# Twelve of a kernel's middle loads joined in pairs, in a ring of six slots instead of five

## The edit

The heads' own tiles go, and the ring has six slots. The two head pieces lie in the sixth slot and the first piece of eight chunks in the fifth. The next 96 chunks are six pieces of sixteen chunks that fill two neighbouring slots each; the four pieces of eight chunks behind them and the nine late pieces stay as they were. A load now waits for the latest piece that lay in any of its slots. The order of chunks, units and adds is the same.

```diff
-SLOTS = 5
+SLOTS = 6
...
+    @property
+    def slots(self):
+        return range(self.slot, self.slot + -(-self.n // SLOT_CHUNKS))
...
-HEAD = [Piece(run_of(("person", 4)), (3, 1), "head_0"), Piece(run_of(("person", 1), ("company", 3)), (1, 3), "head_1")]
-RING = [[(run_of(("person", 8)), FOURS)] for _ in range(11)]
...
+PIECES = [Piece(run_of(("person", 4)), (3, 1), 5), Piece(run_of(("person", 1), ("company", 3)), (1, 3), 5, 4 * CHUNK),
+          Piece(run_of(("person", 8)), FOURS, 4)]
+MIDDLE = run_of(("person", 84), ("company", 16), ("movie", 28))
+LONG = 6
+for _c in range(0, LONG * 2 * SLOT_CHUNKS, 2 * SLOT_CHUNKS):
+    PIECES.append(Piece(MIDDLE[_c:_c + 2 * SLOT_CHUNKS], 2 * FOURS, SLOTS + _c // SLOT_CHUNKS))
+for _c in range(LONG * 2 * SLOT_CHUNKS, len(MIDDLE), SLOT_CHUNKS):
+    PIECES.append(Piece(MIDDLE[_c:_c + SLOT_CHUNKS], FOURS, SLOTS + _c // SLOT_CHUNKS))
+_slot = SLOTS + len(MIDDLE) // SLOT_CHUNKS
+for _splits in (((3, -1, 1, -1),), ((3, -1, 1),), ((3, 2),), ((3, 1), (3,)), ((3,), (2,), (1,), (1,))):
...
-        ring = sb("ring", [P, SLOTS, SLOT_CHUNKS * CHUNK], I32)
-        heads = [sb(f"head_{i}", [P, p.words], I32) for i, p in enumerate(HEAD)]
+        ring = sb("ring", [P, SLOTS * SLOT_CHUNKS * CHUNK], I32)
...
-                before = BEFORE_SLOT.get(i, -1)
-                if before >= 0:
-                    emptied = max(k for k, p in enumerate(PIECES) if p.home == "ring" and p.slot == before)
+                before = [k for k in range(i) if any(slot - SLOTS in PIECES[k].slots for slot in PIECES[i].slots)]
+                if before:
+                    emptied = max(before)
                     sp.wait_ge(products, UNITS_TO[emptied])
                     sp.wait_ge(summed, ADDS_TO[emptied])
```

More of the change, by code:

```diff
@@ L45 @@
     split: tuple
-    home: str
-    slot: int = 0
+    slot: int
     at: int = 0
+    late: bool = False
     @property
@@ L63 @@
 FOURS = (3, -1, 3, -1)
-HEAD = [Piece(run_of(("person", 4)), (3, 1), "head_0"), Piece(run_of(("person", 1), ("company", 3)), (1, 3), "head_1")]
-RING = [[(run_of(("person", 8)), FOURS)] for _ in range(11)]
[L66 to L75, removed]
-    _at = 0
[L77 to L81, removed]
+PIECES = [Piece(run_of(("person", 4)), (3, 1), 5), Piece(run_of(("person", 1), ("company", 3)), (1, 3), 5, 4 * CHUNK),
[8 more added lines that the diff above has]
+for _splits in (((3, -1, 1, -1),), ((3, -1, 1),), ((3, 2),), ((3, 1), (3,)), ((3,), (2,), (1,), (1,))):
+    _at = 0
+    for _split in _splits:
+        PIECES.append(Piece(run_of(("movie", sum(map(abs, _split)))), _split, _slot, _at, True))
+        _at += PIECES[-1].words
+    _slot += 1
 assert {n: sum(p.chunks.count(n) for p in PIECES) for n in BIG} == WHOLE
@@ L103 @@
 for _i, _p in enumerate(PIECES):
-    _late = _p.home == "ring" and _p.slot >= LATE_FROM
     _c = 0
@@ L109 @@
         else:
-            ADDS.append((_i, "late" if _late else _p.chunks[_c], _c, _n, 1 if _i == N_PIECES - 1 else 0))
+            ADDS.append((_i, "late" if _p.late else _p.chunks[_c], _c, _n, 1 if _i == N_PIECES - 1 else 0))
         _c += abs(_n)
@@ L183, in tile_of @@
             p = PIECES[i]
-            if p.home == "ring":
-                return ring[:, p.slot % SLOTS, p.at:p.at + p.words]
-            return heads[i][:]
+            at = p.slot % SLOTS * SLOT_CHUNKS * CHUNK + p.at
+            return ring[:, at:at + p.words]
         def indices(i, c, n):
```

## The computation

```python
def _norm_rows(emb, s):
    mask = s != 0
    safe = jnp.where(mask, s, jnp.ones_like(s))
    return jnp.where(mask[:, None], emb / safe[:, None], emb)

# d, m, c, p, q: float32 of [512 x 12], [512 x 7500], [512 x 32], [512 x 12500], [512 x 2500]
decades = _norm_rows(d @ W_dec, jnp.sum(d, axis=1))
movies = m @ W_mov
decades = _norm_rows(decades, jnp.sum(m, axis=1))
categories = _norm_rows(c @ W_cat, jnp.sum(c, axis=1))
persons = _norm_rows(p @ W_per, jnp.sum(p, axis=1))
companies = _norm_rows(q @ W_com, jnp.sum(q, axis=1))
return jnp.concatenate([decades, movies, categories, persons, companies], axis=1)
```

## Baseline

| what | before |
|---|---|
| time, median of three | 134.95 us |
| the profiled execution's own time; its span | 135.15 us; 133.3 us |
| granted TensorE clock, mean over the span | 0.974 |
| busy: TensorE, VectorE, ScalarE | 112.3, 91.0, 88.3 us |
| bytes moved; mean rate | 52.83 MB; 396 GB/s |
| DMA rate in slices 20 to 25 of 40 (3.33 us each) | 437, 436, 420, 417, 432, 412 GB/s |
| DMA rate in slices 33 to 36 of 40, counted from 0 | 416, 413, 412, 409 GB/s |
| issue to landing, the seventeen pieces of 2304 KB | 21.7 us (median) |
| chain that ended last | DMA 52%, PE 41%, ACT 3%, DVE 1% of the span |

### Its profile

One profiled execution on the slowest core, in us unless ns is written; L12 is line 12 of the kernel. 1 busy time (PEld: TensorE's weight loads), 2 busy tenths in 40 slices (PEclk: granted clock), 3 DMA queues, 4 the chain that ended last, 5 costly groups with the idle time before them and its releaser, 6 DMA issues.

```text
span 133.3 us, 2704 instructions
## 1 busy us (share of the span) xinstructions
PE 112.3 (84%) x1172; PEld 71.8 (54%) x1172; DVE 91.0 (68%) x71; ACT 88.3 (66%) x94; POOL 4.6 (3%) x13
## 2 busy tenths in 40 slices
PE   0089999989798797887978879799799799999990
PEld 0057656646355463454634536366577567866670
DVE  0227199975748558485584855949989998799962
ACT  3285191957759568495685955949659598798920
POOL 8500000000000000000000000000000000000000
PEclk9999959999999999999999999999999999959999
DMA  4999999999999999999999999999999999999802
GB/s 122 404 451 426 409 425 443 437 426 426 420 415 437 443 432 420 420 420 432 437 436 420 417 432 412 437 436 426 415 432 425 429 420 416 413 412 409 329 14 79
DMA packets 4940, 52.83 MB, mean 396 GB/s; under 512 B 561, under 2 KB 1201, under 8 KB 1985
## 3 DMA queue, kind: packets, MB, share of 16 engines
q1 hardware_dynamic: 4784, 52.53, 93.8%
q10 hardware_dynamic: 144, 0.13, 0.3%
HBM read 52.01 MB, written 0.66 MB: 395 GB/s over the span
## 4 chain that ended last, share of the span: by engine, by line
DMA 52%; PE 41%; ACT 3%; DVE 1%; issue 0%; ACTq 0%
DMA ring<-x_piece 48%; PE emb_ps_movie L314 15%; PE emb_ps_person L314 13%; PE movie_sum_ps L326 4%; DMA head<-x_piece 4%; PE emb_ps_company L314 4%; ACT floats L249 3%; PE sum_ps_person L314 3%; PE decade_ps L334 1%; PE category_ps L314 1%; PE sum_ps_company L314 1%; PE decade_ps L326 0%; DVE result_decade L305 0%; DVE inverse L269 0%; DVE is_zero L267 0%
## 5 line engine op out<-in xcount | busy, mean ns | idle before, releaser
L249 ACT CAST floats<-ring 128x1024 f32<-128x1024 int32 (+1 forms) x86 | 81.2, 1012 | 33.3 <-DMA ring<-x_piece 32.7
L292 DVE TENSOR_TENSOR running_person<-running_person,ring 128x1536 f32<-128x1536 f32 x23 | 40.4, 1758 | 22.0 <-DMA ring<-x_piece 20.8
L314 PE MATMUL emb_ps_person<-floats,ring 128*64 128x256 f32 x368 | 45.2, 386 | 8.4 <-ACT floats L249 8.4
L314 PEld LDWEIGHTS emb_ps_person<-floats,ring 128*64 128x64 f32 x368 | 24.9, 138 | 26.9 <-ACT floats L249 16.2
L314 PE MATMUL emb_ps_movie<-floats,ring 128*64 128x256 f32 x232 | 29.2, 399 | 1.4 <-ACT floats L249 1.4
L314 PEld LDWEIGHTS emb_ps_movie<-floats,ring 128*64 128x64 f32 x232 | 16.1, 142 | 9.6 <-ACT floats L249 2.2
L292 DVE TENSOR_TENSOR running_late<-running_late,ring 128x1536 f32<-128x1536 f32 (+2 forms) x13 | 16.5, 1266 | 2.3 <-DMA ring<-x_piece 0.7
L314 PE MATMUL sum_ps_person<-floats,ones 128*64 128x256 f32 (+1 forms) x96 | 14.4, 379 | 0.0
L292 DVE TENSOR_TENSOR running_movie<-running_movie,ring 128x1536 f32<-128x1536 f32 x7 | 12.3, 1759 | 1.1 <-DMA ring<-x_piece 0.5
L314 PE MATMUL emb_ps_person<-floats,head 128*64 128x256 f32 x20 | 4.4, 601 | 7.1 <-ACT floats L249 7.1
L292 DVE TENSOR_TENSOR running_company<-running_company,ring 128x1536 f32<-128x1536 f32 x4 | 7.0, 1758 | 4.1 <-DMA ring<-x_piece 3.8
(11 more groups left out here) (62 smaller groups left out, 41.9 us busy)
## 6 DMA issues: line engine op xcount, KB each, us to landing
ring<-x_piece SPq DMA_DIRECT2D x17, 2304.0 KB, 21.7
ring<-x_piece SPq DMA_DIRECT2D x2, 1440.0 KB, 16.1
head<-x_piece SPq DMA_DIRECT2D x2, 1152.0 KB, 6.9
ring<-x_piece SPq DMA_DIRECT2D x1, 1728.0 KB, 19.0
ring<-x_piece SPq DMA_DIRECT2D x2, 864.0 KB, 13.3
ring<-x_piece SPq DMA_DIRECT2D x1, 1152.0 KB, 12.7
mixed<-x_mixed SPq DMA_DIRECT2D x1, 640.0 KB, 6.7
ring<-x_piece SPq DMA_DIRECT2D x1, 576.0 KB, 13.3
```

The source lines that it names most:

```text
L249: nc.scalar.copy(unit_floats(u)[:, 0:n * BATCH], indices(i, c, n)).then_inc(converted, 1)
L292: nc.vector.tensor_tensor(total, total, indices(i, c, n), ALU.add).then_inc(summed, 1)
L314: last = nc.tensor.matmul(ps[h * FACTORS:(h + 1) * FACTORS, :], w, idx[:, h * HALF:(h + 1) * HALF], start=start, stop=stop)
```

## Measured

Change in run time: +0.68%.

The changed kernel takes 135.53 us, the median of fifteen runs (135.29 to 137.03), against 134.90 us for the kernel before, timed beside it (134.76 to 135.27). The ratio is 1.0068 with a 95% interval of 1.0049 to 1.0087: slower, by 0.63 us.

A forecast was written before the change was run, and what follows sets the result against it. The prediction took the DMA to bound the middle and TensorE's gapless run the tail. From 134.95 us it added 1.8 for the tail and took off 0.6 for longer rows: 136.2 us, range 134.5 to 137.8.

The forecast's parts named there:

- The middle stays bound by the DMA, with a third transfer queued.: Middle: a ring of six keeps the queue filled, the next long piece needing 11 us, so the DMA still bounds it.
- TensorE enters a gapless tail with one piece of eight chunks more, 1.8 us net, of which the earlier landing takes 0.6 off.: Handover after the last long piece: 4.35 us more TensorE work, less about 2.5 us idle, leaves 1.8; longer rows take 0.6.
- the 4.35 us counted: Handover: TensorE's extra piece of eight chunks, counted as 2 x 1.73 us and two direct sums of 0.45.
- 2.2 us of idle time instead of 2.5: Idle time the backlog fills: 0.75 and 0.68 us up to 111.25, about 0.3 in each of four pieces, together about 2.5.
- This tail sets the end.: From the cast of the piece landed at 105.43 us, TensorE runs without a gap to the end; 1.8 us was added there.
- VectorE has little room to catch up either.: Tail: VectorE is busy 20.7 of 22.25 us; no term for it in the sum.
- Longer rows give back 0.6 us.: Six long pieces: longer rows may move a little faster, some 412 against about 426 GB/s; 0.6 us taken back, an estimate.
- the 1.7 us of the forecast's way to a faster kernel: Rates up 2 to 3%, last long piece about 1.7 us earlier, more idle time: end at 134.4 us; chance of faster 0.19.

## Looking back

### Why the forecast had the direction right and the mechanism only in part

The main cause of the measured 0.63 us is VectorE's queue of adds behind the last long transfer, which brings sixteen chunks at one landing. VectorE then has four adds to do instead of two: two more, or 3.78 us at 1.89 us from add to add. In the kernel before, VectorE still waited 1.98, 0.47 and 0.75 us for data behind that landing; with 0.13 us in place of each wait, the usual gap between two adds, that gives back 2.81 us. The landing came 0.32 us earlier (83.16 against 83.48 us). The rest is 0.65 us, and its last add ended 0.69 us later (129.84 against 129.15 us).

Three measurements carry this. Without 48 of TensorE's matmuls (some 1.35 us) the changed kernel still took 135.49 us, and TensorE waited for VectorE. With two of VectorE's reciprocals (1.75 us each) left out as well it took 134.53 us. And from the last long landing to its last add VectorE took 46.68 us, without a wait, in the changed kernel, 46.69 us in the same kernel with the sums of the movies' running blocks three units apart instead of in one stretch, and 46.68 us in the one without those sums; the kernel before took 45.67 us, three waits included.

These runs show that VectorE's queue is enough to hold the end, not that it is the only thing that would. TensorE's tail ends within 0.1 us of it in the changed kernel, and by an estimate it would cost as much: in the kernel before the slow clock had cost TensorE 1.63 us, and its last sums ended only 0.26 us behind the end that VectorE allowed. At the full clock it would have had the difference, 1.37 us, to spare, and of its 2.06 us of delay some 0.7 us is left. The changed kernel with VectorE alone relieved was not run.

*The middle stays bound by the DMA, with a third transfer queued.* Right. The long transfers were worked on from 61.33, 72.25 and 83.16 us, and the last of them was issued 22.84 us before it landed, two periods ahead. The data rate was 427 to 429 GB/s in each stretch of 11 us from 28 to 72 us.

*TensorE enters a gapless tail with one piece of eight chunks more, 1.8 us net, of which the earlier landing takes 0.6 off.* The mechanism is right and the size too small: TensorE's sums stood 2.06 us later, not 1.2. The first eight chunks of the last long piece took 4.62 us (84.31 to 88.93 us) instead of the 4.35 us counted, the landing gave back 0.32 us, and the backlog filled 2.2 us of idle time instead of 2.5: TensorE was 4.29 us late at the second half of that piece (88.93 against 84.64 us) and 2.06 us late at the movies' sums (115.08 against 113.02 us).

*This tail sets the end.* This is the step that failed. In the profile before, TensorE's tail contained a stretch at a granted clock of 0.56 (116.20 to 120.00 us), where sixteen matmuls took 3.41 us instead of 1.78. The forecast took it for granted that this was the floor. It was not: with the movies' sums spread in that way and the clock at 1.00 the kernel before still took 134.86 us, since VectorE's last add ended at 129.13 us, as it had with the slow clock (129.15). Of the 2.06 us, 1.63 (3.41 less 1.78) only took the place of what the slow clock had cost, and TensorE's last sums started 0.37 us later.

*VectorE has little room to catch up either.* It was named and left out of the sum. It is the term that holds the end of the changed kernel, and of the kernel before where the clock does not fall: 0.69 us at its last add, 0.63 us in the time. The chain that ended last had shown none of its adds in the tail, because TensorE at the slow clock ended 0.3 us behind it.

*Longer rows give back 0.6 us.* Mis-sized. Sixteen chunks landed in 10.92 us (61.33 to 72.25) against 2 x 5.49 = 10.98 before; the last long transfer landed 0.32 us earlier, and the sixth long one 0.26 to 0.62 us earlier over the other kernels with at least six. So the 1.7 us of the forecast's way to a faster kernel did not come either. The slower rate of the late pieces was no measure of what longer rows bring in the middle. The Trainium skill, "DMA: Bandwidth & Descriptors", section "Where 436 GB/s comes from", puts the ceiling of the 16 SBUF ports at 435 GB/s. The trace agrees: stretches of 11 us read 425 to 431 GB/s before (28 to 94 us) and 427 to 429 in the changed kernel (28 to 72 us).

So 136.2 us was 0.7 us too high, and that it came so near, with the right sign, is partly luck. TensorE's delay was some 0.9 us larger than the forecast made it, and some 1.4 us of it never reached the time; what did reach it is VectorE's lag, for which the sum had no term.

Open: four of the fifteen runs of the changed kernel took 136.95 to 137.03 us, 1.4 to 1.5 us more. That is near the 1.63 us that a stretch at the slow clock behind the movies' sums would cost in its tail, and none of the seven runs with the sums spread took more than 135.41. But two of the ten runs without those sums and without the two reciprocals took 135.75 and 135.88 us, 1.2 to 1.4 us above their median, so another cause is possible: each profiled kernel with long transfers shows at least one fall of the clock between 28 and 83 us, at different times, and behind the last landing such a fall would go straight into TensorE's tail. None of these runs was profiled, so the cause is not shown.

### What to carry to other kernels

Joining two transfers delivers their data as one lump. When smaller pieces follow, every consumer is behind by the half of the lump that used to arrive earlier; what this costs is that half, with whatever else stands in the consumer's queue before its next wait, less the idle time that the consumer has left from there to the end. (With eight long transfers the companies' division, 2.94 us, came behind the landing too, and the kernel took 139.13 us.) So do that sum for each engine with work in the tail, not only for the one on the chain that ended last, and check whether the engine on the chain was slow there for a reason of its own, such as its clock. Ending the long transfers one earlier (five instead of six, 134.68 us) left room to absorb the lump.

### What the runs showed of the hardware that was not expected

The granted clock of TensorE fell to 0.50, which is 1.2 of 2.4 GHz, from about 116.2 to 119.6 us in the profile of the kernel before, where sixteen matmuls took 3.41 us (116.17 to 119.58), although its busy time was full: the fall came behind 63 one-column matmuls in 1.81 us (113.02 to 114.84 us). The same instructions in the changed kernel, 2.06 us later, were followed by a clock of 1.00, and so were those of the kernel before once the sums were spread. The Trainium skill, "TensorE: Matmul & The Clock Gate", section "What's actually happening", names the two levels of 1.2 and 2.4 GHz and says that activity releases the throttle. The trace agrees with the levels (16 matmuls in 3.41 and 1.78 us); why the one run of sums was followed by a fall and the other was not stays open.

The clock also fell in the middle of the changed kernel, at 74 to 78 us, behind an idle time of 2.0 us in which TensorE waited for a long transfer. The rows give the stretch, its length, the busy time of TensorE, its weight loads, VectorE, ScalarE and GpSimd, then the granted clock (0.61 and 0.54), the DMA share and GB/s:

```profile
74.00:76.00 2.00, 2.00 (x14) 0.97 (x12) 1.79 (x3) 2.00 (x3) 0.00 (x0) 0.61 1.11 479
76.00:78.00 2.00, 2.00 (x12) 1.12 (x10) 1.90 (x2) 2.00 (x4) 0.00 (x0) 0.54 0.77 332
```

It stretched sixteen matmuls from 2.03 to 2.87 us. The wait before, of 2.2 us at 62.48 us, had been followed by a clock of 1.00, so the idle time alone does not say when the clock falls. The last long transfer landed at 83.16 us all the same, and TensorE started on it once its first cast was done.
